# Conditioned residual stack on one core: key stores, the o_t layout and the decoded factors moved

## The diff under test

Four edits. In each step the four stores of the keys are issued behind all twelve copies into gram, and the load of keys_v behind the o_t moves of the step; for the first step the mask rows go behind gram too, and the middle and low parts are split before the weights are permuted. o_t is laid out so that a partition's row is contiguous, 1 KB for each t. The decoder's loads stand behind the first o_t moves, the multiplication of the factors (now into x2 and out_sb) runs on GpSimd in step 1, and the inner matrices run behind layer 1 of step 1, in a bank of the values' output.

```diff
-        o_t = sb("o_t", [P, KC, CH, XT, GC])
+        o_t = sb("o_t", [P, CH, KC, XT, GC])
...
-                    .rearrange("p (b k r) -> p b k r", b=B, k=KC) for m in (x1, x2)]
+                    .rearrange("p (b k r) -> p b k r", b=B, k=KC) for m in (x2, out_sb)]
...
-                start = a.i == 0
-                if not start:
-                    store_keys(0)
-                    store_keys(1)
                 wait(sp, g_mm, read)
...
-                    if c == "m" and not start:
-                        store_keys(2)
-                        store_keys(3)
-                if start:
-                    for q in range(4):
-                        store_keys(q)
+                if a.i == 0:
+                    mask_rows(0)
+                for q in range(4):
+                    store_keys(q)
+                if a.i == 0:
                     sp.wait_ge(su_rows_ev, 3)
                     sp.dma_start(rows_dram, row_sb[0:B, :]).then_inc(st_rows, 16)
+            def load_values(a):
+                read, stored = CH * (a.i - 1), 64 * (a.uses + 1)
                 sp.wait_ge(st_keys[a.par], stored)
                 wait(sp, av_mm, read)
                 sp.dma_start(keys_v[:, a.par, :, :], keys_dram[a.par].rearrange("q j t d g -> (q j t) d g"))\
...
                     spread(following(s))
+                if "B" in stages:
+                    sp.wait_ge(o_ev, CH * (s.i + 1))
+                    for t in range(CH):
+                        sp.dma_start(o_t[:, t].rearrange("p k x g -> p (k x g)"),
+                                     o_rows[32 * t:32 * t + D].rearrange("p (a k) x g -> p a (k x g)", k=KC))\
+                            .then_inc(ld_o, 16)
+                if "P" in stages:
+                    load_values(following(s))
+                if "B" in stages:
+                    load_gates(s)
                 if s.i == 0:
                     decoder_in()
-                if "B" in stages:
-                    sp.wait_ge(o_ev, CH * (s.i + 1))
-                    for t in range(CH):
-                        sp.dma_start(o_t[:, :, t].rearrange("p k x g -> p k (x g)"),
-                                     o_rows[32 * t:32 * t + D].rearrange("p h x g -> p h (x g)")).then_inc(ld_o, 16)
-                    load_gates(s)
...
-            mask_rows(0)
             sp.wait_ge(part_pads, 3)
             spread(Step(0, 0, 0))
+            load_values(Step(0, 0, 0))
...
                     residue(following(s))
+                if s.i == 1:
+                    scale_decoded()
                 if "C" in stages:
                     modulate_low_rank(c)
...
-                if s.i == 0:
-                    pool.wait_ge(ld_u, 64)
-                    pool.wait_ge(ld_pads, 16 * 6)
...
-                    for n in range(2):
-                        pool.tensor_tensor(u_scaled[n], u_all, gate_cols[:, n].unsqueeze(3)
-                                           .to_broadcast([P, B, KC, RANK]), ALU.mult).then_inc(su_ug, 1)
...
+                if c.i == 0:
+                    dve.wait_ge(su_m2, KC)
                 dve.tensor_tensor(x2[:, o, :], y[:, o, :], x1[:, o, :], ALU.add).then_inc(x2_done, 1)
...
-                m_psum = psum[:, PC, 0:B * RANK].rearrange("p (s b r) -> p s b r", b=NB, r=RANK)
+                m_psum = psum[:, OB + 1, 0:B * RANK].rearrange("p (s b r) -> p s b r", b=NB, r=RANK)
...
                     split_high(a)
-                if s.i == 1:
-                    keep_matrices()
...
                     add_l1(c, 1)
+                if s.i == 1:
+                    keep_matrices()
...
             split_high(first)
+            split_middle(first)
+            split_low(first)
...
-            split_middle(first)
-            split_low(first)
             prepare_a(following(first))
...
+                if s.i == 1 and n == 1:
+                    pe.wait_ge(su_m_ev, NB)
...
-                    mm(psum[:, PC, 0:B * RANK], up_t[:, k, :], u_scaled[0][:, :, k, :], start=(k == 0), stop=False)
+                    mm(psum[:, OB + 1, 0:B * RANK], up_t[:, k, :], u_scaled[0][:, :, k, :], start=(k == 0), stop=False)\
+                        .then_inc(su_m2, 1)
...
                 if c.i == 0:
-                    pe.wait_ge(su_m_ev, NB)
                     pe.wait_ge(ld_pads, 16 * 6)
...
-                            src = o_t[:, k, :, 4 * b:4 * b + 4, :].rearrange("p c x g -> p x c g")
+                            src = o_t[:, :, k, 4 * b:4 * b + 4, :].rearrange("p c x g -> p x c g")
...
                     project_keys(a)
-                if s.i == 1:
-                    inner_matrices()
...
                     layer1(c)
+                if s.i == 1:
+                    inner_matrices()
```

More of the change, by code:

```diff
@@ L220, in cond_resid_kernel @@
         su_m = sem("su_m")
+        su_m2 = sem("su_m2")
         su_m_ev = sem("su_m_ev")
@@ L349, in spread @@
             def spread(a):
-                evacuated, read, split, stored = 4 * (a.i + 1), CH * (a.i - 1), a.i + 1, 64 * (a.uses + 1)
+                evacuated, read, split = 4 * (a.i + 1), CH * (a.i - 1), a.i + 1
                 sp.wait_ge(keys_ev, evacuated)
@@ L398, in body @@
                     spread(following(s))
-                if s.i == 0:
-                    decoder_in()
                 if "B" in stages:
@@ L404, in body @@
                     for t in range(CH):
-                        sp.dma_start(o_t[:, :, t].rearrange("p k x g -> p k (x g)"),
-                                     o_rows[32 * t:32 * t + D].rearrange("p h x g -> p h (x g)")).then_inc(ld_o, 16)
+                        sp.dma_start(o_t[:, t].rearrange("p k x g -> p (k x g)"),
[4 more added lines that the diff above has]
+                if "B" in stages:
                     load_gates(s)
+                if s.i == 0:
+                    decoder_in()
                 if "C" in stages:
@@ L513, in modulate_low_rank, with scale_decoded @@
                 pool.tensor_tensor(w_up[:, :], w_up[:, :], up_row[:, 1, :], ALU.add).then_inc(gate_mul, 1)
+            def scale_decoded():
+                pool.wait_ge(ld_u, 64)
+                pool.wait_ge(ld_pads, 16 * 6)
+                pool.tensor_tensor(table_c[:, :, 16], ybias[:, :], b_dec_c[:, :].to_broadcast([P, STEPS]),
+                                   ALU.add).then_inc(su_uadd, 1)
+                pool.tensor_tensor(u_all, u_all,
+                                   b_dec_t[:, :, :].rearrange("p c k -> p (c k)").unsqueeze(1)
+                                   .to_broadcast([P, B, KC * RANK]).rearrange("p b (c k) -> p b c k", c=KC),
+                                   ALU.add).then_inc(su_uadd, 1)
+                pool.wait_ge(su_uadd, 2)
+                pool.wait_ge(su_rows_ev, 1)
+                for n in range(2):
+                    pool.tensor_tensor(u_scaled[n], u_all, gate_cols[:, n].unsqueeze(3)
+                                       .to_broadcast([P, B, KC, RANK]), ALU.mult).then_inc(su_ug, 1)
             def body(s, stages):
@@ L1043, in inner_matrices @@
                 for k in range(KC):
-                    mm(psum[:, PC, 0:B * RANK], up_t[:, k, :], u_scaled[0][:, :, k, :], start=(k == 0), stop=False)
+                    mm(psum[:, OB + 1, 0:B * RANK], up_t[:, k, :], u_scaled[0][:, :, k, :], start=(k == 0), stop=False)\
+                        .then_inc(su_m2, 1)
                 for k in range(KC):
-                    last = mm(psum[:, PC, 0:B * RANK], ones[:, :], u_scaled[1][:, :, k, :],
+                    last = mm(psum[:, OB + 1, 0:B * RANK], ones[:, :], u_scaled[1][:, :, k, :],
                               start=False, stop=(k == KC - 1))
```

## The program it belongs to

```python
def modulated_linear(x, s, aff_w, aff_b, w, b):
    style = s @ aff_w.T + aff_b
    w_mod = w[None] * style[:, None, :]
    w_mod = w_mod * rsqrt(sum(w_mod * w_mod, axis=2) + EPS)[:, :, None]
    return einsum('bni,boi->bno', x, w_mod) + b

# layer 0: q = k = v = kx, attention among the 16 heads of one token
kx = modulated_linear(x, cond, k_aff_w, k_aff_b, k_w, k_b).reshape(B, N, H, D)   # H = D = 16
scores = einsum('bnhd,bnjd->bnhj', kx, kx) / sqrt(D)
att = einsum('bnhj,bnjd->bnhd', softmax(scores), kx).reshape(B, N, F)
x = x + modulated_linear(att, cond, o_aff_w, o_aff_b, o_w, o_b)
# layer 1: modulated linear with gain, bias and clip
x = x + clip(demodulated(x, cond, weight) + bias, -256, 256)
# layer 2: down to 64, relu, up; both weights gated by cond
x = x + relu(x @ w_down[b]) @ w_up[b]
# layer 3: weights decoded from cond, of rank 30
U = (cond @ W_dec + b_dec).reshape(B, 257, 30)
param = einsum('bik,kj->bij', U, V)
x = x + x @ param[:, :-1] + param[:, -1]
```

## The kernel as it stood

| | |
|---|---|
| time, median of 3 | 332.96 us |
| the profiled execution | 333.33 us, span 331.6 us |
| mean granted TensorE clock | 0.875 of full |
| TensorE busy | 254.0 us, 77% |
| VectorE busy | 212.1 us, 64% |
| ScalarE busy | 160.3 us, 48% |
| GpSimd busy | 134.7 us, 41% |
| chain that ended last | PE 30%, SyncE issues 26%, DMA 17%, issue 10%, DVE 7% |
| of it, by line | SyncE L372 14%, DMA gram<-part_l 12%, PE L1064 8% |
| issue to landing, gram<-part_l | 6.7 us median |
| issue to landing, keys_dram<-keys | 6.7 us median |
| issue to landing, o_t<-o_rows | 4.3 us median |

### Its profile

How to read it: one execution, slowest core, us unless ns; L and a number is a source line. 1 busy time by engine, 2 the same in 40 slices (tenths; PEclk the granted TensorE clock), 3 DMA queues, 4 the chain that set the end, 5 groups by cost and what they waited for, 6 DMA issues and landing times.

```text
span 331.6 us, 9369 instructions
## 1 busy us (share of the span) xinstructions
PE 254.0 (77%) x3981; PEld 195.4 (59%) x3981; DVE 212.1 (64%) x356; ACT 160.3 (48%) x278; POOL 134.7 (41%) x136
## 2 busy tenths in 40 slices
PE   3859963529489869869987998699699686864873
PEld 2716752417268658648856885587488475743642
DVE  0216466944259978957996899589869973861220
ACT  2413327522335856555764758294838443571021
POOL 8420405421761534722751575155527522540210
PEclk9766785755899999997998999799979996979889
DMA  6996986997898267978796879779888956005201
GB/s 168 399 225 157 223 199 149 208 223 139 172 204 236 71 128 196 222 215 199 192 227 177 202 185 242 171 206 234 209 198 194 242 135 142 20 1 83 93 0 63
DMA packets 62120, 57.60 MB, mean 174 GB/s; under 512 B 26768, under 2 KB 47296, under 8 KB 61950
## 3 DMA queue, kind: packets, MB, share of 16 engines
q1 hardware_dynamic: 61822, 56.78, 71.6%
q0 software_dynamic: 256, 0.22, 0.2%
HBM read 17.79 MB, written 8.92 MB: 81 GB/s over the span
## 4 chain that ended last, share of the span: by engine, by line
PE 30%; SPq 26%; DMA 17%; issue 10%; DVE 7%; POOL 5%; ACT 3%; ACTq 0%; POOLq 0%; DVEq 0%
SPq L372 14%; DMA gram<-part_l 12%; PE psum L1064 8%; SPq L299 6%; PE psum L996 6%; PE psum L1018 5%; DMA o_t<-o_rows 3%; DMA up_row<-rows_dram 3%; SPq L405 2%; PE psum L1074 2%; PE psum L1034 2%; SPq L355 2%; ACT diag L610 2%; PE psum L1115 2%; DVE z L760 1%
## 5 line engine op out<-in xcount | busy, mean ns | idle before, releaser
L610 ACT ACTIVATE diag<-z_t 32x512 f32<-32x512 f32 x128 | 80.2, 626 | 23.0 <-DVE z_t L777 20.4
L482 POOL TENSOR_TENSOR z<-z,row_inv 128x512 f32<-128x512 f32 x32 | 35.3, 1104 | 102.5 <-DVE row_inv L770 102.5
L599 ACT ACTIVATE z<-z 128x512 f32<-128x512 f32 x32 | 20.2, 632 | 81.1 <-DVE z L760 81.0
L1018 PE MATMUL psum<-gram 98*32 98x32 bf16 x2048 | 38.3, 245 | 20.3 <-DMA gram<-part_l 12.2
L1034 PE MATMUL psum<-diag,keys_v 128*16 128x128 f32 x1024 | 37.5, 297 | 20.0 <-ACT diag L610 20.0
L1018 PEld LDWEIGHTS psum<-gram 98*32 98x32 bf16 x2048 | 35.1, 158 | 26.8 <-issue 12.4
L1034 PEld LDWEIGHTS psum<-diag,keys_v 128*16 128x16 f32 x1024 | 28.5, 113 | 28.7 <-ACT diag L610 20.0
L1064 PE MATMUL psum<-o_t,w_mod 128*128 128x256 f32 x128 | 33.2, 418 | 10.0 <-DMA o_t<-o_rows 8.8
L996 PE MATMUL psum<-x_t,w_mod 128*128 128x256 f32 x128 | 39.6, 477 | 0.4 <-DVE w_mod L896 0.4
L789 DVE COPY o_rows<-psum 128x512 f32<-128x512 f32 x32 | 33.4, 1043 | 5.3 <-PE psum L1034 4.9
L1064 PEld LDWEIGHTS psum<-o_t,w_mod 128*128 128x128 f32 x128 | 26.7, 212 | 15.8 <-DMA o_t<-o_rows 9.7
(11 more groups left out here) (115 smaller groups left out, 335.6 us busy)
## 6 DMA issues: line engine op xcount, KB each, us to landing
gram<-part_h SPq DMA_DIRECT2D x48, 264.0 KB, 5.6
gram<-part_m SPq DMA_DIRECT2D x32, 264.0 KB, 7.5
gram<-part_l SPq DMA_DIRECT2D x16, 264.0 KB, 6.7
x_in<-in_x_dram SPq DMA_DIRECT2D x8, 512.0 KB, 10.6
keys_dram<-keys SPq DMA_DIRECT2D x32, 128.0 KB, 6.7
keys_v<-keys_dram SPq DMA_DIRECT2D x8, 512.0 KB, 3.5
o_t<-o_rows SPq DMA_DIRECT2D x32, 128.0 KB, 4.3
out_dram<-out_sb SPq DMA_DIRECT2D x8, 512.0 KB, 9.1
```

Of the source, the lines that this page charges most:

```text
L482: pool.tensor_tensor(z[:, b], z[:, b], row_inv[:, b, :].unsqueeze(2).to_broadcast([P, GC, 32]), ALU.mult).then_inc(norm_done, 1)
L610: act.activation(diag[r, b, :, r], z_t[r, b], ACT.Copy).then_inc(diag_done, 1)
L1018: last = mm(psum[32 * q:32 * q + 32, SC + n % 2, 32 * g:32 * g + 32], left[:, :, q * G + grp], right[:, :, q * G + grp], start=True, stop= ...
```

## A guess before measuring

It took steady steps to be bound by a loop of scores, key projection, key evacuation, SyncE's issues into gram and their landing. Gains of 8 + 5 + 3 + 1 = 17 us gave 316 us, range 307 to 325.

## Measured

The kernel now needs 2.3% more time.

The changed kernel takes 341.89 us (median of four, 339.03 to 343.87), against 333.79 us (332.01 to 336.69) before: a ratio of 1.0228, 95% interval 1.0121 to 1.0334. It is slower by about 2%.

A forecast was written before the change was run, and what follows sets the result against it.

The forecast's parts named there:

- the first steps: Start and first steps: 5 us before the first output projection, 3 us from the second gram, 1 us from the mask rows.
- the steady steps: Four steps of about 31 us, each to lose TensorE's wait of about 2 us for gram: 8 us.
- so only its own wait can go: Steady steps: TensorE is busy nearly all the rest of the step, so about 2 us can go in each of four.
- keys_v, which the prediction gave nothing: Steady steps: keys_v behind o_t helps keep the next projection from becoming the new wait; given no gain of its own.
- 4 us earlier: Steady steps: 4.14 us of issues and 512 KB of stores leave ahead of the last gram copy; gram lands 4 us or more earlier.
- 5 us of the 10.9 us: First steps: layer 0's projection begins 10.9 us after the keys; with the decoder's chain behind layer 1, 5 us are gained.
- 3 us for an earlier second gram: First steps: the second gram lands some 3 us earlier, by its stores' issues.
- 1 us for the mask rows behind the first: Start of the kernel: moving the mask rows behind the first gram gives perhaps 1 us.
- way to slower: Decoder's loads and multiplication delay step 1 by 13.44 us, o_t takes up the steady gain: 337 us; slower by over 1%, 0.03.
- GpSimd's multiplication (5.9 us): Step 1: GpSimd's 5.9 us stand before the next normalisation, one reason to keep only 5 us of the 10.9.
- The o_t rows: Rows of 1 KB help keep the next projection from becoming the new wait, just in time; given no gain of their own.
- All the slack that it counted: Steady steps: the larger part of gram's 4 us becomes slack, as only about 2 us a step can go.

## Afterwards

### Why the prediction was wrong

The prediction was 316 us, 307 to 325; the kernel took 341.89, against 333.79 before (ratio 1.0228, 1.0121 to 1.0334). The main cause is the order in which SyncE now queues its transfers, at two places of about equal price. With the key stores and the decoder's part both put back, and the rest of the change kept, the kernel took 0.9974 of the time before (0.9933 to 1.0015). With only the stores put back it took 1.0122 (1.0074 to 1.0171), with only the decoder's part put back 1.013 (1.0039 to 1.0221). So each part, where the other is put back, costs some 1.5%, about 5 us, and neither of those two intervals meets that of the run with both put back; together they came to 2.3%. Read by the first o_t issue of each step, the first steps, which were to gain 9 us, lost 0.9, and the steady steps, which were to gain 8 us, lost 9.

**The steady steps: a wait was removed and a longer one put in.** The prediction took the key stores for an obstacle to gram and reckoned that TensorE's wait for gram, about 2 us a step, would go. It went: 12.2 us in all became 4.6. The step that failed is "so only its own wait can go", which took the rest of the step as fixed. The stores had also kept the gram copies away from the loads issued before them, those of the low-rank gates and of the next x. With 5.3 to 5.7 us between the issue of x and the first gram copy, x landed after 10.6 to 11.3 us, in time for its transposes; with 0.8 to 3.1 us between them, after 13.9 to 15.0 us, and TensorE waited, 11.4 us in the whole kernel against 0.9. Behind two of these waits its granted clock was down to 0.50, and the transposes and the products behind them took 1.6 us longer. The transposes stand ahead of the down projection and of the last two value batches, and those let the o_t moves out, behind which the next x is issued. So the wait closes a loop: by the first o_t issue of each step, four steps of 30.8 to 31.1 us became 31.7 to 34.3 us.

It was not x as such. Loading x a step earlier at the same place took away its wait and left the gates' load, 11.6 to 13.0 us on the chain, in its stead (ratio 1.011, 1.0063 to 1.0156). With the gates and x both issued ahead of SyncE's wait for o_rows, both waits left the chain, and steps 2 to 6 took 157.9 us instead of 163.0; the whole kernel took 0.9895 (0.975 to 1.004) of the time before, with the decoder's cost still in it. So the loads pile up behind o_t, and whichever is needed first holds the step. That the gram copies close behind have a part in it is borne out by the stores put back, which shortened the waits for x from 11.4 to 4.0 us. How near they follow is not all of it: in the changed kernel x landed after 14.7 us with gram 3.1 us behind, and in its first step after 4.6 us with gram 0.55 us behind, where the DMA engines had been busy only 30% of the 5.5 us before. So what is queued in front seems to count too, and keys_v, which the prediction gave nothing, moved there. With the stores and the decoder's part put back and keys_v left there, x landed after 11.6 to 12.5 us, TensorE waited 2.4 us for it, and steps 2 to 6 took 157.0 us against 154.4 before (one execution each). No run moves keys_v alone, so its share stays open.

**Gram did not land 4 us earlier.** The prediction counted the issue time of the stores (4.14 us) as time gained for gram. But the first six of gram's twelve copies, those of the h part, took 5.9 to 8.3 us to issue in the four steady steps, before 5.1 to 6.1, and the last two, of the l part, landed after 8.9 us instead of 6.7. In the two steps compared, counted from the step's first o_t issue, the l copies went out after 18.9 us instead of 21.9, and the scores began after 33.1 us instead of 32.0. Behind the same wait for o_rows come keys_v, the gates, x and the twelve copies; that SyncE's issues slow down because the transfers in front are not done fits this, but was not tried apart.

**The first steps: the sum counted the projection and not the loads.** The prediction kept 5 us of the 10.9 us between the keys and the first projection of the attention output, 3 us for an earlier second gram and 1 us for the mask rows behind the first. The scores on the first gram did begin 0.8 us earlier (44.17 against 44.92), those on the second 1.6 us (73.39 against 74.95), and the projection came 13.4 us earlier, at 80.38. But the decoder's loads, moved behind o_t, keys_v and the gates, had their factors ready 10.1 us later (91.56 against 81.47), and GpSimd multiplies them ahead of the third softmax normalisation of step 1, so that step 1's first o_t issue came at 117.03, before at 116.18. The prediction had named a delay by these loads as its way to slower; in its sum it priced GpSimd's multiplication (5.9 us) and not the later landing. With the loads alone back at their old place, and the multiplication and the inner matrices still behind layer 1, the kernel took 1.0099 (1.0051 to 1.0148), about as with the whole part put back (1.013), and step 1 ended 3.2 us earlier than in the changed kernel, with the whole part 4.2 us: the loads' place carries most of the cost, not the moved arithmetic.

**What was right.** The o_t rows got nothing in the sum, and the run that kept them, with keys_v, the mask rows and the split as changed, shows no difference in its time (0.9974); no run has the rows alone. The Trainium skill (DMA: Bandwidth & Descriptors, section Specifications) puts the smallest transfer for line rate at 512 B, which the old rows already had. By that, doubling them should change little, and the trace agrees: 4.3 us to landing before, 4.1 us after.

**The range** rested on gains that add up while each loss is covered by slack. All the slack that it counted lay on the same DMA engines and on SyncE's one order of issues. Its way to slower, at a chance of 0.03, came to 337 us by the decoder's loads and a wait for o_t. The loads were rightly named; the wait that came is for x, and the time 5 us longer.

### What to carry to other kernels

A transfer taken out from ahead of another is also a gap taken away behind the one before: when all loads go through one issuing engine, list what is issued until it lands and ask for each when it is needed, not only for the transfer that is waited for now. Loads that depend on nothing belong ahead of the issuing engine's wait, where little is issued behind them: there x landed after 4.9 to 6.3 us here. And a consumer moved later does not make its load less urgent if another engine's next piece of work stands behind it in order.

### What the runs showed of the hardware

An issue on SyncE is no fixed cost. The pair of decoder loads took 2.95 us to issue in the kernel before, with keys_v alone issued just ahead of it, and 9.22 us in the changed kernel, with o_t, keys_v and the gates issued in the 9 us ahead; six gram copies took 5.25 us in one step and 8.27 us in the other.

A transfer's landing depends on what is queued on both sides of it. The same 512 KB of x landed after 4.9 us with the DMA engines busy in front but nothing except the gates issued behind it for 8 us; after 4.6 us with gram 0.55 us behind it but the engines busy only 30% of the 5.5 us in front; after 10.6 to 11.3 us with the engines 78 to 85% busy in front and gram 5.3 to 5.7 us behind; and after 13.9 to 15.0 us with the engines about 90% busy in front and gram 0.8 to 3.1 us behind. The last two also differ in when keys_v went out, so the numbers give the size of the effect and not a law.

TensorE's granted clock can drop behind a wait. Behind waits for x of 2.83 and 3.15 us it was at 0.50 of full, the lower of its two levels (1.2 of 2.4 GHz), and eight transposes took 1.97 us; behind waits of 1.50 and 2.49 us it stayed at full, and they took 1.09 us. The kernel before had its drop behind the wait for gram: there, in three steady steps, the key projection took 4.72 to 5.08 us at 0.73 to 0.78, where it takes 3.72 us at full. So the drop moved in part with the wait, and the means of the whole executions (0.875 before, 0.885 after) do not show it.
